# Cross-attention with a routed feed-forward: q and k kept apart, two heads on the row halves of TensorE

## Chip, cores and metric

The kernel runs on one core of one Trainium2 chip. The metric is device time in microseconds (us) of one execution; lower is better. All times below are of that core.

## What is computed

```python
x = x + tanh(g_xattn[0]) * xattn(layernorm(x), ctx, mask, W_q, W_k, W_v, W_o, b_o)
x = x + tanh(g_ffn[0]) * ffn(layernorm(x), W1, b1, W2, b2, Wr, br)
# xattn: 4 batches, 256 tokens, 256 context rows, 8 heads of 64
q, k, v = x @ W_q, ctx @ W_k, ctx @ W_v          # 128 -> 512, 96 -> 512
sim  = where(mask, q @ k.T * 64**-0.5, -max)
out  = softmax(sim) @ v @ W_o + b_o
# ffn: 8 experts, 128 -> 512 -> 128, each token to the argmax of softmax(x @ Wr + br)
for i in range(8):
    xi  = x * (indices == i)
    out = out + relu(xi @ W1[i] + b1[i]) @ W2[i] + b2[i]
```

## The kernel before

Everything stays in SBUF; each engine has its own instruction stream, written out by hand, and the streams meet at semaphores, so an engine's order is the order of its source. There are four stages: a start (loads, weights, the turned inputs), a loop over 16 pairs of heads (4 batches times 4 pairs), a router tail for the last batch, and the feed-forward over 15 tiles of 128 routed rows.

**The loop on TensorE.** Step t does, in this order: `scores(t)`, `queries(t + 5)`, `attend(t - 1)`, `scores_for_max(t + 4)`. Between them stand small uses of one shared PSUM bank, `bank_misc` (values, turned maxima, output projection, router logits and ranks), in an order that `misc_uses` gives. A product that must be accurate is done in three matmuls of rounded parts (`hi` by `hi`, `hi` by `lo`, `lo` by `hi`), in the format F32R; a plain F32 matmul shows as two instructions ("passes") in the profile.

Before the change W_q and W_k of a head are folded at the start into one matrix of 128x96 (`a_hi`, `a_lo`), so that `queries` gives, for two heads, a 96-row query of 512 columns (`q_hi`, `q_lo`) which meets the context itself (`ctx_hi`, `ctx_lo`). A 97th row carries the mask line in the first pass of scores (`ctx_mask`, L1069, four matmuls of 256 columns) and the negated row maxima in the second (L1099, six matmuls of 512 columns for a pair, L1099 to L1101). The row maxima go from VectorE (`row_max`, L734) through a transpose (`turn_max`) and a ScalarE copy (`keep_max`) to a DMA of SyncE that writes that 97th row.

**The other engines in a step.** ScalarE: `guess(t - 2)` (a first reciprocal through logarithm and exponential), two exponentials of 128x512 (L582), and the copy `keep_q`. VectorE: `row_max`, `normalise(t - 2)` (a Newton step and the product), `keep_q_lo` (L726), the residual and the routing of an earlier batch. GpSimd: the sum of the two key blocks (L440), constants, and the row DMAs.

The tiling of TensorE matters here. `attend` gives each head its own 64 columns of the array; `weights_product` (L1010) uses 64 rows of it for each head; all the rest takes the whole array.

## Time and profile before

| what | us |
|---|---|
| median of 3 runs (range) | 159.09 (158.76 to 159.76) |
| the profiled execution | 158.5 |
| its span, first to last instruction | 156.8 |
| start, until the first scores | 21.5 |
| loop, until the last `attend` | 80.2 |
| router tail and first tile load | 16.3 |
| feed-forward | 38.8 |

The profile is of one execution. Busy times are sums over an engine's instructions; an engine's matmuls overlap in their pipeline, so what a matmul costs is read from the distance between the starts of neighbours, not from its duration.

### The profile page before, as it was taken

Reading aid. Unit: us, or ns where it says so; the run is one execution under the profiler, and the core shown is the slowest. Engines: PE = TensorE matmul, PEld = TensorE weight load, DVE = VectorE, ACT = ScalarE, POOL = GpSimd, SP = SyncE. Lnnn points to the kernel's source line nnn. Section 1 sums busy time; section 2 is a strip of 40 time slices with the busy share of each in tenths; the row PEclk is TensorE's granted clock in tenths of the full one; section 3 lists DMA queues with packets and bytes.
Section 4 is the critical chain, followed back from the end, with each engine's and each line's share of the span. In section 5 each row is a group of like instructions: output and inputs, shape, how many; then the busy total and the mean of one; then the engine's idle time right before and its main releaser. Section 6 shows DMA issues by size and latency. Waiting matters only on the chain.

```text
span 156.8 us, 3216 instructions
## 1 busy us (share of the span) xinstructions
PE 143.6 (92%) x1046; PEld 118.7 (76%) x1046; DVE 91.6 (58%) x251; ACT 76.7 (49%) x191; POOL 71.0 (45%) x87
## 2 busy tenths in 40 slices
PE   5799999799999999999999999989787999999950
PEld 5578788577777787779766686677786999999940
DVE  0655995989767767648986378485930333333210
ACT  3137948358566365673346834311005566655710
POOL 4271845688793403332253522616500255544460
PEclk9999999999999999999999999999569999999996
DMA  4850100964919639379369350010135444000000
GB/s 130 212 150 14 37 5 3 327 176 162 302 51 313 191 99 312 98 191 298 86 184 286 95 178 2 0 67 35 70 101 136 119 113 124 26 24 29 16 4 0
DMA packets 20676, 18.67 MB, mean 119 GB/s; under 512 B 2708, under 2 KB 18816, under 8 KB 20660
## 3 DMA queue, kind: packets, MB, share of 16 engines
q1 hardware_dynamic: 18180, 16.09, 36.1%
q0 software_dynamic: 864, 1.58, 3.0%
q10 hardware_dynamic: 1616, 0.79, 2.1%
q8 instruction: 9, 0.15, 0.4%
q14 instruction: 7, 0.06, 0.1%
HBM read 8.10 MB, written 10.59 MB: 119 GB/s over the span
## 4 chain that ended last, share of the span: by engine, by line
PE 79%; DMA 7%; DVE 4%; POOL 3%; issue 3%; ACT 1%; SPq 0%; ACTq 0%; POOLq 0%
PE bank_pv L1117 9%; PE bank_s L1069 6%; PE bank_s L1099 5%; PE bank_s L1100 4%; PE bank_s L1101 4%; PE bank_s L1266 4%; PE bank_pv L1266 4%; PE bank_q L1282 4%; PE bank_misc L1282 4%; PE bank_pv L1121 4%; PE bank_misc L1130 3%; DMA wk_sb<-in_L_xattn_W_k_dram 3%; DMA routed<-rows,slot 2%; PE bank_q L1028 2%; DMA probs<-routed 2%
## 5 line engine op out<-in xcount | busy, mean ns | idle before, releaser
L440 POOL TENSOR_TENSOR p_sum<-probs 128x512 f32<-128x512 f32 x16 | 20.4, 1276 | 33.6 <-ACT probs L582 31.3
L582 ACT ACTIVATE probs<-bank_s,mask_bias 128x512 f32<-128x512 f32 x32 | 21.5, 682 | 8.4 <-PE bank_s L1101 8.4
L734 DVE TENSOR_REDUCE maxima<-bank_s 128x2 f32<-128x512 f32 x32 | 20.5, 683 | 2.3 <-PE bank_s L1069 2.1
L1117 PE MATMUL bank_pv<-probs,v_sb 128*64 128x256 f32 x128 | 17.3, 392 | 0.0
L499 POOL DMA_INDIRECT out_dram<-a_place,probs x7 | 7.5, 1065 | 16.6 <-DVE a_place L964 16.6
L960 DVE COPY w_tile<-w_sb 128x516 f32 x15 | 6.4, 429 | 13.2 <-issue 7.9
L632 ACT ACTIVATE xsT<-bank_s 128x128 f32<-128x128 f32 x15 | 4.1, 278 | 19.8 <-PE bank_s L1256 19.8
L1099 PE MATMUL bank_s<-q_hi,ctx_hi 97*128 97x512 f32 x32 | 13.6, 426 | 0.0
L726 DVE TENSOR_TENSOR q_lo<-bank_q,q_hi 96x512 fp32r<-96x512 f32 x13 | 8.9, 685 | 7.6 <-ACT q_hi L551 7.6
L1069 PEld LDWEIGHTS bank_s<-ctx_mask,q_hi 97*128 97x128 f32 x64 | 8.8, 189 | 5.7 <-issue 2.9
L1069 PE MATMUL bank_s<-ctx_mask,q_hi 97*128 97x256 f32 x64 | 12.0, 304 | 0.9 <-DVE maxima L734 0.8
L1100 PE MATMUL bank_s<-q_lo,ctx_hi 96*128 96x512 f32 x32 | 12.7, 397 | 0.0
L1101 PE MATMUL bank_s<-q_hi,ctx_lo 96*128 96x512 f32 x32 | 12.7, 395 | 0.0
L1117 PEld LDWEIGHTS bank_pv<-probs,v_sb 128*64 128x64 f32 x128 | 7.8, 136 | 4.8 <-issue 2.1
L590 ACT ACTIVATE r_ln<-bank_pv 128x256 f32<-128x256 f32 x16 | 6.0, 374 | 8.9 <-PE bank_pv L1121 8.9
L747 DVE SCALAR_TENSOR_TENSOR r_u<-r_t,r 128x256 f32<-128x256 f32 x16 | 9.9, 620 | 0.5
L499 POOL DMA_INDIRECT out_dram<-x_sb,rows x7 | 7.2, 1035 | 6.5 <-DVE x_sb L964 6.2
L641 ACT ACTIVATE a_place<-bank_s,w_tile 128x128 f32<-128x128 f32 x30 | 9.3, 366 | 0.9 <-PE bank_s L1266 0.9
L551 ACT ACTIVATE q_hi<-bank_q 96x512 fp32r<-96x512 f32 x13 | 7.7, 591 | 4.3 <-PE bank_q L1030 4.2
L1121 PE MATMUL bank_pv<-p_sum,ones_v 128*64 128x256 f32 x64 | 9.6, 379 | 0.0
L641 ACT ACTIVATE a_place<-bank_pv,w_tile 128x128 f32<-128x128 f32 x30 | 9.5, 381 | 0.0
L454 POOL DMA_INDIRECT routed<-rows,slot x8 | 8.1, 1017 | 3.0 <-issue 1.2
(220 smaller groups left out, 344.0 us busy)
## 6 DMA issues: line engine op xcount, KB each, us to landing
routed<-pad SPq DMA_DIRECT2D x13, 642.5 KB, 6.2
w_sb<-in_L_ffn_W_dram SPq DMA_DIRECT2D x4, 768.0 KB, 6.9
rows<-routed SPq DMA_DIRECT2D x8, 128.5 KB, 2.1
w_sb<-in_L_ffn_W_dram SPq DMA_DIRECT2D x2, 512.0 KB, 4.8
probs<-routed SPq DMA_DIRECT2D x6, 128.5 KB, 2.2
x_sb<-in_x_dram SPq DMA_DIRECT2D x2, 256.0 KB, 5.5
ctx_sb<-in_ctx_dram ACTq DMA_DIRECT2D x1, 384.0 KB, 7.8
wq_sb<-in_L_xattn_W_q_dram ACTq DMA_DIRECT2D x1, 256.0 KB, 3.1
```

Of the source, the lines that this page charges most:

```text
L440: pool.tensor_tensor(p_sum[:, n % 2, :], probs[:, n % 2, 0, :], probs[:, n % 2, 1, :], ALU.add)\
L499: pool.indirect_dma_start(out=out.rearrange("b n d -> (b n) d"), out_offset=token, in_=y_out(k), in_offset=None, bounds_check=T - 1, oob_i ...
L582: act.activation(probs[:, n % 2, jb, :], bank_s2[i % 2][:, :], ACT.Exp, bias=mask_bias[:, b * JB + jb:b * JB + jb + 1]).then_inc(s["exp_do ...
L641: ins = act.activation(hT[:, k % 2, i * P:(i + 1) * P], h_bank(k, half)[:, c * P:(c + 1) * P], ACT.Relu, bias=w1_tile[:, k % 2, F + i:F + ...
L734: dve.tensor_reduce(maxima[:, b, 2 * hp:2 * hp + 2, ib], bank_s1[n % 2][:, :].rearrange("p (h j) -> p h j", h=2), AX.X, ALU.max)\
L1069: mm = pe.matmul(bank_s1[n % 2][:, k * J:(k + 1) * J], q_hi[:, b % QB, at:at + P], ctx_mask[:, b * J:(b + 1) * J], start=True, stop=True)
L1099: pe.matmul(dst, ctx_hi[:, keys], q_hi[:, b % QB, cols], start=True, stop=False)
L1100: pe.matmul(dst, ctx_hi[0:C, keys], q_lo[:, m % QP, :], start=False, stop=False)
L1101: pe.matmul(dst, ctx_lo[:, keys], q_hi[0:C, b % QB, cols], start=False, stop=True)\
L1117: pe.matmul(dst[DH * k:DH * (k + 1), 0:S], v_sb[:, b % 2, jb, h * DH:(h + 1) * DH], probs[:, n % 2, jb, k * S:(k + 1) * S], start=(jb == 0 ...
L1121: mm = pe.matmul(dst[DH * k:DH * (k + 1), S:2 * S], ones_v[:, :], p_sum[:, n % 2, k * S:(k + 1) * S], start=True, stop=True)
L1266: mm = pe.matmul(h_bank(k, half)[:, c * P:(c + 1) * P], w1_tile[:, k % 2, i * P:(i + 1) * P], xsT[:, k % 2, :], start=True, stop=True)
```

## The change

1. The folded matrices go. `queries` now does q (128 rows: two heads of 64) and k (the same) into the two halves of one bank, three matmuls of 256 columns each; `qk_hi`, `qk_lo` hold both. The weights are split into parts from SBUF at the start (ScalarE and VectorE), and the transposes and products of the weights go.
2. Scores contract over 64 rows for each head: head 0 on rows 0 to 63 of the array, head 1 on rows 64 to 127, each head with a PSUM bank of its own (`banks_s1`, `banks_s2`). The mask line and the negated maxima are added by a matmul of their own with `first_rows`, of which one row per half is one.
3. `scores_for_max(t + 4)` moves behind `scores(t)`; the maxima of pairs 1 and 3 use the banks of the scores; `row_max` is one reduction over 1024 elements; each exponential reads both banks, after all scores of the pair.
4. GpSimd writes the mask line and zeroes; it no longer writes rows of ones nor the context's low part (VectorE does that).
5. The router bias is added on VectorE for batches 0 to 2 (a matmul before). `r0` has two buffers. Two short runs of matmuls that do no work of the result grow: 7 to 20 at the start, and 7 more ahead of the 14 before the first tile. The context comes in two loads, the first ahead of W_q.

The core of the diff:

```diff
-    WARM_UP = 7
+    WARM_UP = 20
...
             def row_max(m):
                 b, hp = divmod(m, HP)
-                for ib in range(IB):
-                    n = m * IB + ib
-                    dve.wait_ge(s["s1_ready"], n + 1)
-                    dve.tensor_reduce(maxima[:, b, 2 * hp:2 * hp + 2, ib],
-                                      bank_s1[n % 2][:, :].rearrange("p (h j) -> p h j", h=2), AX.X, ALU.max)\
-                       .then_inc(s["max_done"], 1)
+                dve.wait_ge(s["s1_ready"], 2 * (m + 1))
+                dve.tensor_reduce(maxima[:, b, 2 * hp:2 * hp + 2, :].rearrange("p h n -> p (h n)"),
+                                  banks_max(m)[:, :, :].rearrange("p k (n j) -> p (k n) j", n=IB), AX.X, ALU.max)\
+                   .then_inc(s["max_done"], 1)
...
             def queries(n):
...
-                for k in range(2):
-                    cols = slice((2 * hp + k) * C, (2 * hp + k + 1) * C)
-                    mm = three(q_bank(n)[0:C, k * S:(k + 1) * S], a_hi[:, cols], a_lo[:, cols],
-                               xT_hi[:, toks], xT_lo[:, toks])
-                mm.then_inc(s["qt_ready"], 1)
+                three(q_bank(n)[:, 0:S], wq_hi[:, pair], wq_lo[:, pair], xT_hi[:, toks], xT_lo[:, toks])
...
+                three(q_bank(n)[:, S:S + J], wk_hi[:, pair], wk_lo[:, pair], ctx_hi[:, keys], ctx_lo[:, keys])\
+                    .then_inc(s["qt_ready"], 1)
...
             def scores_for_max(m):
...
+                for k in range(2):
+                    pe.matmul(banks_max(m)[:, k, :], first_rows[HEADS[k], :], keys[HEADS[k], :, :].broadcast_to([DH, IB, J]),
+                              start=True, stop=False)
                 for ib in range(IB):
...
                     for k in range(2):
-                        at = (2 * hp + k) * S + ib * P
-                        mm = pe.matmul(bank_s1[n % 2][:, k * J:(k + 1) * J], q_hi[:, b % QB, at:at + P],
-                                       ctx_mask[:, b * J:(b + 1) * J], start=True, stop=True)
+                        mm = pe.matmul(banks_max(m)[:, k, ib * J:(ib + 1) * J], qk_hi[HEADS[k], m % QP, ib * P:(ib + 1) * P],
+                                       qk_hi[HEADS[k], m % QP, S:S + J], start=False, stop=(ib == IB - 1))
...
             def scores(m):
...
-                    pe.matmul(dst, ctx_hi[:, keys], q_hi[:, b % QB, cols], start=True, stop=False)
-                    pe.matmul(dst, ctx_hi[0:C, keys], q_lo[:, m % QP, :], start=False, stop=False)
-                    pe.matmul(dst, ctx_lo[:, keys], q_hi[0:C, b % QB, cols], start=False, stop=True)\
-                      .then_inc(s["s2_ready"], 1)
+                if m == 0:
+                    pe.wait_ge(s["max_done"], 4)
+                else:
+                    pe.wait_ge(s["exp_done"], JB * m)
+                for k in range(2):
+                    at = ((m % 2) * 2 + k) * S
+                    pe.matmul(banks_s2[:, k, :], first_rows[HEADS[k], :],
+                              neg_rows[HEADS[k], half_n % MAX_SLOTS, None, at:at + S].broadcast_to([DH, JB, S]),
+                              start=True, stop=False)
+                for w, q in ((qk_hi, qk_hi), (qk_hi, qk_lo), (qk_lo, qk_hi)):
+                    for jb in range(JB):
+                        for k in range(2):
+                            done = w is qk_lo and jb == JB - 1
+                            mm = pe.matmul(banks_s2[:, k, jb * S:(jb + 1) * S], w[HEADS[k], slot, S + jb * P:S + (jb + 1) * P],
+                                           q[HEADS[k], slot, 0:S], start=False, stop=done)
...
             def logits(b):
...
-                    pe.matmul(dst, xnT[:, k, :], wr_sb[:, :], start=True, stop=False)
-                    mm = pe.matmul(dst, ones_f[0:1, :], br_sb[:, :], start=False, stop=True)
+                    mm = pe.matmul(dst, xnT[:, k, :], wr_sb[:, :], start=True, stop=True)
...
+            for _ in range(KEEP_WARM // 2):
+
+                pe.matmul(bank_s2[1][:, P:2 * P], first_rows[:, :], first_rows[:, :], start=True, stop=True)
```

How the order of instructions changes, at three places (lines of each kernel's own source).

TensorE in the loop, from `attend(3)` to the scores of pair 5, before (`bank_misc<-ident,maxima` is `turn_max`):

```order
L1117 MATMUL bank_pv<-probs,v_sb 64x256 x4
L1121 MATMUL bank_pv<-p_sum,ones_v 64x256 x2
L1069 MATMUL bank_s_0<-ctx_mask,q_hi 128x256 x2
L1069 MATMUL bank_s_1<-ctx_mask,q_hi 128x256 x2
L1075 MATMUL bank_misc<-ident,maxima 8x128
L1099 MATMUL bank_s_0<-q_hi,ctx_hi 128x512
L1100 MATMUL bank_s_0<-q_lo,ctx_hi 128x512
L1101 MATMUL bank_s_0<-q_hi,ctx_lo 128x512
L1099 MATMUL bank_s_1<-q_hi,ctx_hi 128x512
L1100 MATMUL bank_s_1<-q_lo,ctx_hi 128x512
L1101 MATMUL bank_s_1<-q_hi,ctx_lo 128x512
```

and after, the same place (`banks_s` are both pairs of score banks):

```order
L1080 MATMUL bank_pv<-probs,v_sb 64x256 x4
L1084 MATMUL bank_pv<-p_sum,ones_v 64x256 x2
L1031 MATMUL bank_misc<-ident,maxima 8x128
L1055 MATMUL banks_s<-neg_rows,first_rows 128x512 x2
L1062 MATMUL banks_s<-qk_hi 128x256 x4
L1062 MATMUL banks_s<-qk_lo,qk_hi 128x256 x4
L1062 MATMUL banks_s<-qk_hi,qk_lo 128x256 x4
L1020 MATMUL banks_s<-mask_add,first_rows 128x512 x2
L1024 MATMUL banks_s<-qk_hi 128x256 x4
L976 MATMUL bank_q<-xT_hi,wq_hi 128x256
```

The matmuls for the maxima moved from behind `attend` to behind the scores, so that both kinds that use row halves stand together; `turn_max` now stands alone between the column halves of `attend` and the row halves of the scores.

TensorE at the start, before:

```order
L983 MATMUL bank_s_1<-ident 128x128 x7
L986 MATMUL bank_q<-ident,wq_sb 128x128 x4
L990 MATMUL bank_pv<-ident,wk_sb 128x96 x4
L1010 MATMUL bank_s_1<-wkT,wqT 128x96
L1010 MATMUL bank_q<-wkT,wqT 128x96
L996 MATMUL bank_s_0<-ident,rows 128x128 x4
L1010 MATMUL bank_pv<-wkT,wqT 128x96 x6
L1021 MATMUL bank_s_0<-ident,ctx_sb 96x128 x4
L1021 MATMUL bank_s_1<-ident,ctx_sb 96x128 x4
L1024 MATMUL bank_misc<-ident,mask_f 128x8
L1028 MATMUL bank_q<-xT_hi,a_hi 96x256
```

and after:

```order
L955 MATMUL banks_s<-ident 128x128 x20
L959 MATMUL banks_s<-ident,rows 128x128 x4
L969 MATMUL banks_s<-ident,ctx_sb 96x128 x8
L972 MATMUL bank_misc<-ident,mask_f 128x8
L976 MATMUL bank_q<-xT_hi,wq_hi 128x256
L977 MATMUL bank_q<-xT_lo,wq_hi 128x256
```

All work on the weights left TensorE, and the turned rows of x now stand right behind 20 idle matmuls.

VectorE from the mask to the maxima of pair 3, before (`mask_bias` is the last piece of the start):

```order
L694 SCALAR_TENSOR_TENSOR a_lo<-bank_pv,a_hi 128x3x96 x2
L718 TENSOR_SCALAR mask_bias<-bank_misc 128x8
L726 TENSOR_TENSOR q_lo<-bank_q,q_hi 96x512
L734 TENSOR_REDUCE maxima<-bank_s_0 128x2
L734 TENSOR_REDUCE maxima<-bank_s_1 128x2
L734 TENSOR_REDUCE maxima<-bank_s_0 128x2
L734 TENSOR_REDUCE maxima<-bank_s_1 128x2
L726 TENSOR_TENSOR q_lo<-bank_pv,q_hi 96x512 x2
```

and after, up to the maxima of pair 3:

```order
L675 TENSOR_TENSOR ctx_lo<-banks_s,ctx_hi 96x512 x2
L695 TENSOR_SCALAR mask_bias<-bank_misc 128x8
L702 TENSOR_TENSOR qk_lo<-bank_q,qk_hi 128x512
L708 TENSOR_REDUCE maxima<-banks_s 128x4 x2
L702 TENSOR_TENSOR qk_lo<-bank_pv,qk_hi 128x512 x2
L824 TENSOR_SCALAR ntg<-tg 128x1
L708 TENSOR_REDUCE maxima<-banks_s 128x4
L702 TENSOR_TENSOR qk_lo<-bank_q,qk_hi 128x512
L708 TENSOR_REDUCE maxima<-banks_s 128x4
```

The order of VectorE stays; the context's low part came to it, and a pair's two reductions became one. The first scores, which before waited only for the maxima of pairs 0 and 1, now wait for the last row here.

## Rows read from the trace of the kernel before

**Rows 1.** Page, part 4: the chain that ended last, by engine.
```profile
PE 79%; DMA 7%; DVE 4%; POOL 3%; issue 3%; ACT 1%; SPq 0%; ACTq 0%; POOLq 0%
```
**Rows 2.** Stretches: us; PE, PEld, DVE, ACT, POOL busy; granted clock; DMA share, GB/s.
```profile
21.50:101.70 80.20, 79.36 (x529) 59.45 (x527) 57.69 (x144) 44.88 (x92) 37.80 (x48) 1.00 0.57 164
...
109.70:116.50 6.80, 5.92 (x31) 5.83 (x32) 4.93 (x26) 0.00 (x0) 2.35 (x3) 0.50 0.20 65
116.60:118.00 1.40, 0.46 (x4) 0.26 (x3) 0.00 (x0) 0.00 (x0) 0.00 (x0) 1.00 0.72 200
```
**Rows 3.** Timeline of TensorE, loop step 5: start, duration, instruction, count.
```profile
45.00 0.49 PE L1099 MATMUL bank_s<-q_hi,ctx_hi 97*128 97x512 f32 x1
...
46.50 0.28 PE L1028 MATMUL bank_q<-xT_hi,a_hi 128*96 128x256 f32 x1
...
47.09 0.28 PE L1030 MATMUL bank_q<-xT_hi,a_lo 128*96 128x256 f32 x1
47.30 1.08 PE L1117 MATMUL bank_pv<-probs,v_sb 128*64 128x256 f32 x8
...
48.75 0.74 PE L1069 MATMUL bank_s<-ctx_mask,q_hi 97*128 97x256 f32 x4
49.33 0.40 PE L1099 MATMUL bank_s<-q_hi,ctx_hi 97*128 97x512 f32 x1
49.56 0.40 PE L1100 MATMUL bank_s<-q_lo,ctx_hi 96*128 96x512 f32 x1
```
**Rows 4.** Timeline of TensorE, the products of the weights at the start.
```profile
8.22 0.50 PE L1010 MATMUL bank_s<-wkT,wqT 64*128 64x96 f32 x1 [0.67 <-ACT wkT L513]
8.23 0.53 PE L1010 MATMUL bank_q<-wkT,wqT 64*128 64x96 f32 x1
...
9.94 1.60 PE L1010 MATMUL bank_pv<-wkT,wqT 64*128 64x96 f32 x12
11.47 0.87 PE L1021 MATMUL bank_s<-ident,ctx_sb 128*96 128x128 f32 x3
```
**Rows 5.** Timeline of the start, several engines (PEld is the load of weights).
```profile
1.57 3.06 PEld L983 LDWEIGHTS bank_s<-ident 128*128 128x128 f32 x14 [1.57 <-POOL ident L346]
...
7.25 1.11 DVE L687 TENSOR_SCALAR rows<-x_sb,moments,rstd 128x128 f32<-128x128 f32 x4 [0.65 <-POOL rstd L357]
...
10.05 0.60 ACT L524 ACTIVATE xT_hi<-bank_s 128x512 fp32r<-128x512 f32 x1 [0.69 <-PE bank_s L996]
...
15.44 0.75 PE L1069 MATMUL bank_s<-ctx_mask,q_hi 97*128 97x256 f32 x4
...
16.02 2.62 DVE L734 TENSOR_REDUCE maxima<-bank_s 128x2 f32<-128x512 f32 x4
...
21.62 0.40 PE L1099 MATMUL bank_s<-q_hi,ctx_hi 97*128 97x512 f32 x1
```
**Rows 6.** Timeline of TensorE, idle matmuls ahead of the first tile.
```profile
111.08 5.97 PE L1249 MATMUL bank_s<-ident 128*128 128x128 f32 x28
118.03 0.41 PE L1256 MATMUL bank_s<-ident,probs 128*128 128x128 f32 x2 [0.98 <-DMA probs<-routed]
```
**Rows 7.** Timeline of TensorE, sums over the experts in the tail.
```profile
105.49 1.93 PE L1231 MATMUL bank_q<-w_sb,others 128*8 128x128 f32 x64
107.36 0.38 PE L1202 MATMUL bank_s<-br_sb,ones_f 1*128 1x8 f32 x2
```
**Rows 8.** Page, part 5: the remainder of the queries on VectorE, loop instances.
```profile
L726 DVE TENSOR_TENSOR q_lo<-bank_q,q_hi 96x512 fp32r<-96x512 f32 x13 | 8.9, 685 | 7.6 <-ACT q_hi L551 7.6
```
**Rows 9.** Timeline, router logits of batch 2, the next `attend`, routing on VectorE.
```profile
98.95 0.39 PE L1148 MATMUL bank_misc<-wr_sb,xnT 128*128 128x8 f32 x2
...
100.21 1.08 PE L1117 MATMUL bank_pv<-probs,v_sb 128*64 128x256 f32 x8
...
100.53 0.17 DVE L781 TENSOR_TENSOR ties<-bank_misc,top 128x16 f32<-128x16 f32 x1
```
**Rows 10.** Timeline of TensorE, the matmuls for the maxima of pair 5.
```profile
29.54 1.01 PE L1069 MATMUL bank_s<-ctx_mask,q_hi 97*128 97x256 f32 x4 [0.81 <-DVE maxima L734]
```

More of the change, by code:

```diff
@@ L52, in gated_xattn_moe @@
     PAIRS = B * HP
-    WARM_UP = 7
+    WARM_UP = 20
+    MAX_SLOTS = 3
     KEEP_WARM = 14
@@ L207, in gated_xattn_moe @@
         ld_x = [sem(f"ld_x{g}") for g in range(G)]
-        row_set = [[sem(f"row_set{b}_{half}") for half in range(2)] for b in range(B)]
+        row_set = [sem(f"row_set{i}") for i in range(2 * B)]
         tile_loaded = [sem(f"tile_loaded{k}") for k in range(TILES)]
@@ L283, in _ @@
             sp.dma_start(wk_sb[:, :], w_k).then_inc(s["ld_wk"], 16)
-            sp.dma_start(mask_line_words[C:C + 1, :], mask.rearrange("(a b) j -> a (b j)", a=1)).then_inc(s["ld_mask_line"], 16)
+            sp.wait_ge(s["lines_zeroed"], 1)
+            for at in (0, DH):
+                sp.dma_start(mask_line_words[at:at + 1, :], mask.rearrange("(a b) j -> a (b j)", a=1))\
+                  .then_inc(s["ld_mask_line"], 16)
             sp.dma_start(mask_words[:, :], mask.rearrange("b (n p) -> (b n) p", p=P // 4)).then_inc(s["ld_mask_rows"], 16)
@@ L688, in norm_x, with keep_ctx_lo @@
                                       ALU.subtract, ALU.mult).then_inc(s["xn_ready"], 1)
[L690 to L697 removed]
+            def keep_ctx_lo(g):
+                cols = slice(g * 512, (g + 1) * 512)
+                dve.wait_ge(s["ctx_hi_kept"], g + 1)
+                dve.tensor_tensor(ctx_lo[:, cols], bank_s2[g][0:C, :], ctx_hi[:, cols], ALU.subtract)\
+                   .then_inc(s["ctx_lo_kept"], 1)
             def keep_x_lo(g, bk):
@@ L1000, in turn_later_x @@
                 turn_x(1, bank_misc).then_inc(s["misc_filled"], 1)
-            pe.wait_ge(s["wqT_kept"], 1)
-            pe.wait_ge(s["wkT_kept"], 1)
-            def weights_product(pairs):
-                for k in pairs:
-                    for g in range(2):
-                        part = slice(DH * g, DH * (g + 1))
-                        mm = pe.matmul(a_bank(g, FIRST if k == 0 else REST)[:, k * C:(k + 1) * C], wqT[part, k * P:(k + 1) * P],
-                                       wkT[part, k * C:(k + 1) * C], start=True, stop=True)
-                        if k in (0, HP - 1):
-                            mm.then_inc(s["a_ready"], 1)
-            weights_product([0])
             turn_x(0, bank_s1[0]).then_inc(s["x_turned"], 1)
-            weights_product(range(1, HP))
-            pe.wait_ge(s["ld_ctx"], 16)
             for g in range(2):
+                pe.wait_ge(s[f"ld_ctx{g}"], 16)
                 for k in range(4):
@@ L1177, in _ @@
             for t in range(-LEAD, PAIRS):
-                parts = {"scores": lambda: scores(t) if t >= 0 else None,
+                parts = {"scores": lambda: (scores(t) if t >= 0 else None, scores_for_max(t + LEAD - 1) if 0 <= t and t + LEAD - 1 < PAIRS else None),
                          "queries": lambda: queries(t + LEAD) if t + LEAD < PAIRS else None,
                          "attend": lambda: attend(t - 1) if t >= 1 else None,
-                         "maxima": lambda: scores_for_max(t + LEAD - 1) if 0 <= t + LEAD - 1 < PAIRS else None}
+                         "maxima": lambda: scores_for_max(t + LEAD - 1) if t < 0 and t + LEAD >= 1 else None}
                 if t == PAIRS - LEAD + 1:
@@ L1200, in turn_block @@
             def turn_block(i):
-                pe.matmul(bank_s2[i][:, 0:E], ones_f[0:1, :], br_sb[:, :], start=True, stop=False)
+                if i == 0:
+                    pe.wait_ge(s["ld_br"], 16)
+                    pe.wait_ge(s["pool_step"], consts[0])
+                pe.matmul(bank_s2[i][:, 0:E], ones_f[0:1, :], br_sb[0:1, :], start=True, stop=False)
                 pe.wait_ge(s["xn_ready"], NB + last * IB + i + 1)
```

242 lines of the change are left out of this document (105 added, 137 removed).

## The prediction

> **What bounds the kernel now.** I read the chain that ended last first: TensorE holds 79% of it, no other engine more than 4% [rows 1]. Then the stretches: in the loop, from the first scores to the end of the last `attend`, TensorE is busy 79.36 of 80.20 us, VectorE 57.69, ScalarE 44.88, GpSimd 37.80, at the full granted clock [rows 2]. So the loop is worth what its matmuls take, and the other engines have about a quarter of it to spare. Last, one step of the loop, start by start [rows 3]: the scores take 45.00 to 46.50, the queries to 47.30, `attend` to 48.75, the matmuls for the maxima to 49.33. The reader is to see there what a matmul costs in a stream: 512 columns .23 (49.33 to 49.56), 256 columns .118 (46.50 to 47.09 in five starts).
>
> I make the sum against the profiled execution, 158.5 us (span 156.8, and 1.7 around it); it lies .4% under the median of 159.09, and I move the difference to the median.
>
> **The scores on row halves.** Before, a pair costs six matmuls of 512 columns, 6 x .234 = 1.40. After, it is two of 512 and twelve of 256, issued alternately to rows 0 to 63 and rows 64 to 127. If two halves run side by side, these are one round of .234 and six rounds of .117, together .94; if not, 2 x .234 + 12 x .117 = 1.87. The trace shows halves of rows at one place: two products of the weights start .01 apart, and twelve passes, six pairs, go from 9.94 to 11.47 [rows 4], .25 a pair with the changes of shape at both ends. This is at the lower clock (the passes of the warm-up take 3.06 / 14 = .219 [rows 5], as those at a granted clock of .50 do in rows 6). A pass alone took .219 there, so two halves cost hardly more than one. Column parts show the same at full clock: 64 passes of 128 columns, four parts side by side, take 1.87 [rows 7], .117 for each four, where one pass of the warm-up would be .219 / 2 = .11; and `attend` puts twelve passes into 1.45 [rows 3]. I take side by side: -.47 for each pair, **-7.5 us** for 16. The maxima go from 4 x .117 = .47 to .234 + 2 x .117 = .47: nothing. The queries keep six matmuls of 256 columns: nothing.
>
> **Changes of shape.** Against this stands what a change between whole array, row halves and column halves costs. From the queries to `attend` the first start comes .21 after the last (47.09 to 47.30) instead of .12: +.09, and some .05 more at its second pair. From `attend` to the whole array: 12 passes at .105 end at 48.56, the next start is 48.75, +.2, and the four matmuls behind it take .58 instead of .47 [rows 3]: the first weights were not loaded ahead. So a change costs .1 to .2. Before, a step has two; after, three: column halves to row halves (about .1, since a matmul of 512 columns stands first and hides the second load), row halves to whole (.19), whole to column halves (.145), .44 against .355. That is +.09 in 16 steps, 1.4. In ten steps (2, 4, 6, 8 to 14) a small use of `bank_misc` follows `attend` and puts one whole-array matmul between the two halved shapes: +.15 each, 1.5. Together **+2.9 us**. Nothing in the trace shows row halves at full clock, so I bound it: at .05 for each of the 26 added changes 1.3, at .3 (the six pairs of rows 4 had 1.53 against 6 x .21, .27 for two changes at half clock, so .3 each is generous) 7.8. The Trainium skill has a rule that speaks against the change here: "TensorEngine Tiling (Array Packing)", section Tiling Modes, Key Properties, says that a change of mode, unlike a change of tile, drains the engine. Rows 3 agree that a change is paid; the rule gives no other sum than the rows do.
>
> **The start.** Before, the queries of pair 0 wait for folded weights, and the matmuls for the maxima start at 15.44, the first scores at about 21.5 [rows 5]. After, weights are split on ScalarE and VectorE while x is being normalised; normalised rows end at 8.36 as before (7.25 + 1.11 [rows 5]), since GpSimd's zeroing (3072 columns) fits into its wait for the variances. TensorE comes to the turns of x only after 40 passes of warm-up from about 1.9. If as much of this run goes at the lower clock as of the run from 111.08 (granted .50 up to 116.5, then 1.00 [rows 2, 6]), that is 25 passes at .219 and 15 at .11, done at 9.0; all at the lower clock, at 10.7. From there: turns .5, copy .6 [rows 5], remainder .69 [rows 8], the context's remainder .69, three matmuls and their pipeline .65, copy .6: the maxima matmuls start at 12.8, 2.6 earlier. But VectorE now sets the first scores. They share banks with the maxima of pairs 1 and 3, so they wait for four reductions, and three remainders lie between, in VectorE's order. A reduction of 512 is 2.62 / 4 = .655 [rows 5]; one of 1024 is no more than 1.31 and, since only a fixed part is saved, no less than 1.05; I take 1.2. From 13.5: 4 x 1.2 + 3 x .69 + .3 = 7.2, scores at 20.9. **-.6 us**; the bounds of the reduction give -1.2 to -.2, the clock up to +1.1.
>
> **The router bias.** The logits of a batch are eight passes from 98.95 to 100.21, 1.26 [rows 9]; four go. In three batches of the loop **-1.9 us**. VectorE pays one operation more, .17 and about .2 with its wait [rows 9]; only behind batch 2 does nothing cover it (the last `normalise` queues behind that routing): **+.2 us**.
>
> **Waits.** One goes: TensorE waited .81 for VectorE at 29.54 [rows 10], and the maxima of pair 5 now come earlier in the step. Two come. In step 0 the exponentials begin after all scores of the pair, with a value copy between them, and the scores of pair 1 wait for both; what lies behind on TensorE is only the values and one set of queries. In step 2 `turn_max` queues behind VectorE's copy of the later x, which now comes after a reduction that is released later. Each is bounded by nothing and by a stall like that of rows 10; I take .6 each. Net **+.4 us**. In the other steps the two exponentials have maxima, queries and `attend` (2.7 us) as cover. The second buffer of `r0` frees ScalarE from VectorE; VectorE is the later of the two in the tail, so I cost it at nothing, as I do the mask row on GpSimd (idle until TensorE has the first queries) and the second DMA of each maxima row (two steps of slack). The seven more idle matmuls fit into the .98 that TensorE waited at 118.03 [rows 6], since a clock that rises at the same time takes back most of them.
>
> **Sum.** -7.5 + 2.9 - .6 - 1.9 + .2 + .4 = **-6.5 us**: 152.0 for such an execution, **152.6** for the median.
>
> **Rivals.** (a) The halves do not run side by side. Each pair pays +.94 for scores and +.47 for maxima over my forecast, 22.6 in 16: 175 us. It is slower than before from the point where 29% of the overlap is lost (6.5 / 22.6). For it: no row shows F32R on row halves, nor 256 columns. Against it: rows 4 and 5.
> (b) They overlap in part, because a load of 128 weights does not hide behind a round of .117. Loads that stand bare give .157 for each pass (1.26 / 8 [rows 9]). Eight short rounds in a step at .157: +.32, 5.1 in all, 157.7. A page of the skill has an efficiency for this: "TensorE: Matmul & The Clock Gate", Part 3, measured 3.07 times for four row tiles, not four. By that ratio the 1.40 of scores and maxima would become 1.82, an estimate of 6.7 more and 159.3. The column parts of this trace come nearer to four: .117 for four passes of .11 [rows 7].
> (c) VectorE becomes the bound, or the changes of shape cost .3. VectorE's 57.69 fit into a loop of some 74 us, but its reduction now waits for matmuls that stand behind the scores, and in seven steps residual, normalisation or routing come on top. A stall like rows 10 in most of these: +4 to +5, 157.
> (d) More is gained: a change of shape is nearly free and the start's waits do not come, 149.5.
>
> **Chances.** My forecast, 151 to 155: .50. (d), below it: .12. (c) and costly changes, 155 to 157.5: .16. (b) and whatever ends within 1% of before (157.5 to 160.7; 1% is about what this measurement can tell from no change): .12. (a): .10. So faster .78, same .12, slower .10. The range leaves out (a) and the lowest part of (d), and ends inside (b): 149.5 to 158.5.
>
> **What the changed kernel's profile would show.** Right: pairs of matmuls of 256 columns that start some .01 apart and rounds of .12 on the lines of the scores; a loop step without extras near 3.9 where it was 4.33 (45.00 to 49.33); TensorE still busy over 95% of the loop; first scores near 20.9, with the last reduction as their releaser; logits in .63. Wrong: rounds of .23 (a) or .15 (b); TensorE waiting on reductions or remainders in most steps (c); a granted clock under 1.00 in the loop, which I count on nowhere; a second row DMA that the scores wait for; or idle matmuls at the start that end later than 10 us, with everything behind them later by as much.

## The result, and the profile after

The changed kernel takes **154.2 us** in the median (four executions, 153.7 to 157.0), the kernel before 158.9 in the runs beside it: a ratio of .969 (95% interval .962 to .977), 3% faster. The forecast was 152.6 us, in a range of 149.5 to 158.5. Some executions of a kernel ran longer than its others, mostly with a stretch of lower granted clock; medians and ranges below take in all of them, ratios with an interval only the others. The profiled execution is 153.7 us long (span 151.9), against the 158.5 (span 156.8) on which the forecast was worked out.

The page's chain that ended last, by engine, as in [rows 1], and then from part 5 the group of the reductions:

```profile
PE 73%; DVE 9%; DMA 9%; issue 3%; ACT 2%; POOL 2%; SPq 0%; ACTq 0%; POOLq 0%
...
L708 DVE TENSOR_REDUCE maxima<-banks_s 128x4 f32<-128x1024 f32 x16 | 19.6, 1223 | 10.7 <-PE banks_s L1024 10.5
```

TensorE's share fell from 79 to 73% and VectorE's rose from 4 to 9, mostly at the start (1.3 us of the chain before, 6.4 after): there the first scores now hang on VectorE's reductions. The stretch from the first scores to the last `attend`, as in [rows 2]:

```profile
21.05:96.10 75.05, 73.57 (x665) 54.85 (x665) 54.21 (x129) 44.73 (x91) 33.49 (x45) 1.00 0.61 176
```

The loop lasts 75.05 us where it was 80.20, at the full granted clock, and TensorE is still busy 98% of it: it bounds the kernel as before. Step 5 of the loop, the step of [rows 3], on TensorE (start, duration, instruction, count):

```profile
43.11 0.39 PE L1084 MATMUL bank_pv<-p_sum,ones_v 128*64 128x256 f32 x2
43.42 0.27 PE L1031 MATMUL bank_misc<-ident,maxima 128*8 128x128 f32 x1
43.63 0.50 PE L1055 MATMUL banks_s<-neg_rows,first_rows 64*128 64x512 f32 x2
43.96 0.40 PE L1062 MATMUL banks_s<-qk_hi 64*128 64x256 f32 x4
44.20 0.40 PE L1062 MATMUL banks_s<-qk_lo,qk_hi 64*128 64x256 f32 x4
44.44 0.40 PE L1062 MATMUL banks_s<-qk_hi,qk_lo 64*128 64x256 f32 x4
44.68 0.40 PE L1020 MATMUL banks_s<-mask_add,first_rows 64*128 64x512 f32 x2
44.91 0.40 PE L1024 MATMUL banks_s<-qk_hi 64*128 64x256 f32 x4
45.24 0.39 PE L976 MATMUL bank_q<-xT_hi,wq_hi 128*128 128x256 f32 x1
45.46 0.28 PE L977 MATMUL bank_q<-xT_lo,wq_hi 128*128 128x256 f32 x1
45.58 0.28 PE L978 MATMUL bank_q<-xT_hi,wq_lo 128*128 128x256 f32 x1
...
46.15 1.08 PE L1080 MATMUL bank_pv<-probs,v_sb 128*64 128x256 f32 x8
...
47.68 0.50 PE L1055 MATMUL banks_s<-neg_rows,first_rows 64*128 64x512 f32 x2
```

Read the starts. Four products on row halves take .24 (43.96, 44.20, 44.44), so two run at a time; single records of a later step show a pair starting at 48.016 and 48.019 and the next at 48.133. Then read what stands at each change of shape. Column halves to the whole array: 43.42 is .31 behind the last pair's start, where pairs in the stream stand .21 apart. Whole to row halves: .21 to 43.63, and then **.33** from there to 43.96, although the same two products of 512 columns in mid-stream (44.68 to 44.91) take .23. Row halves to whole: .33 from 44.91 for two rounds of .117, so .1 over; and the second product starts .22 behind the first (45.24 to 45.46) where the third starts .12 behind it. So each change is paid twice: at the first product, and again at the first weights behind it.

What TensorE waited for from 21 to 100 us (total, times, longest):

```profile
PE banks_s L1055 <- DVE maxima L708: 1.4, 1, 1.4
PE banks_s L1156 <- DVE a_place L722: 0.9, 1, 0.9
PE banks_s L1055 <- DMA neg_rows<-neg_max: 0.6, 1, 0.6
PE bank_misc L1031 <- DVE xT_lo L681: 0.5, 1, 0.5
PE banks_s L1055 <- ACT probs L563: 0.4, 1, 0.4
```

In this order these are the first scores (at 21.09), the tail behind the loop, the scores of pair 14, the maxima turned in step 2, and the scores of pair 1. The stall of [rows 10] is gone. The router logits of a batch go from 94.31 to 94.85, .54 for four passes, where [rows 9] had 1.26 for eight:

```profile
94.31 0.61 PE L1109 MATMUL bank_misc<-wr_sb,xnT 128*128 128x8 f32 x4
94.85 1.08 PE L1080 MATMUL bank_pv<-probs,v_sb 128*64 128x256 f32 x8
```

### The profile page after: what moved, and what is told of

It reads as the page before. It is cut to its first block, busy times and chain, and to the rows that moved or that the text cites. A ratio compares the mean times of both kernels' runs of the same rounds, so it can differ in the third digit from the quotient of the medians.

```text
span 151.9 us, 3521 instructions
## 1 busy us (share of the span) xinstructions
PE 136.2 (90%) x1203; PEld 112.5 (74%) x1203; DVE 89.9 (59%) x236; ACT 75.1 (49%) x185; POOL 65.4 (43%) x86
## 4 chain that ended last, share of the span: by engine, by line
PE 73%; DVE 9%; DMA 9%; issue 3%; ACT 2%; POOL 2%; SPq 0%; ACTq 0%; POOLq 0%
PE bank_pv L1080 9%; PE banks_s L1062 7%; PE banks_s L1232 5%; PE banks_s L1055 4%; PE bank_pv L1232 4%; PE bank_q L1248 4%; PE bank_misc L1248 4%; PE bank_misc L1093 4%; PE bank_pv L1084 4%; DMA wq_sb<-in_L_xattn_W_q_dram 3%; PE banks_s L1020 3%; PE banks_s L1024 3%; DVE maxima L708 2%; PE bank_misc L976 2%; PE bank_q L976 2%
## 5 line engine op out<-in xcount | busy, mean ns | idle before, releaser
L563 ACT ACTIVATE probs<-banks_s,mask_bias 128x512 f32<-128x512 f32 x32 | 21.3, 685 | 10.2 <-PE banks_s L1062 10.2
L708 DVE TENSOR_REDUCE maxima<-banks_s 128x4 f32<-128x1024 f32 x16 | 19.6, 1223 | 10.7 <-PE banks_s L1024 10.5
L533 ACT ACTIVATE qk_hi<-bank_q 128x512 fp32r<-128x512 f32 x13 | 7.8, 598 | 5.3 <-PE bank_q L978 5.2
L702 DVE TENSOR_TENSOR qk_lo<-bank_q,qk_hi 128x512 fp32r<-128x512 f32 x13 | 8.9, 687 | 2.4 <-ACT qk_hi L533 2.1
L1055 PE MATMUL banks_s<-neg_rows,first_rows 64*128 64x512 f32 x32 | 8.0, 493 | 2.4 <-DVE maxima L708 1.4
L621 ACT ACTIVATE a_place<-banks_s,w_tile 128x128 f32<-128x128 f32 x30 | 9.3, 366 | 0.9 <-PE banks_s L1232 0.9
L1232 PE MATMUL banks_s<-xsT,w_tile 128*128 128x128 f32 x60 | 9.3, 277 | 0.3 <-ACT xsT L612 0.3
L1232 PE MATMUL bank_pv<-xsT,w_tile 128*128 128x128 f32 x60 | 9.2, 275 | 0.0
L1248 PE MATMUL bank_misc<-w_sb,a_place 128*128 x64 | 8.5, 275 | 0.0
L717 DVE TENSOR_TENSOR r_t<-bank_pv,r 128x256 f32<-128x256 f32 x16 | 6.7, 416 | 2.7 <-ACT r L576 2.7
```

Of the source, the lines that this page charges most:

```text
L563: act.activation(probs[:, n % 2, jb, :].rearrange("p (k n) -> p k n", k=2), banks_s2[:, :, jb * S:(jb + 1) * S], ACT.Exp, bias=mask_bias[: ...
L621: ins = act.activation(hT[:, k % 2, i * P:(i + 1) * P], h_bank(k, half)[:, c * P:(c + 1) * P], ACT.Relu, bias=w1_tile[:, k % 2, F + i:F + ...
L708: dve.tensor_reduce(maxima[:, b, 2 * hp:2 * hp + 2, :].rearrange("p h n -> p (h n)"), banks_max(m)[:, :, :].rearrange("p k (n j) -> p (k n ...
L1055: pe.matmul(banks_s2[:, k, :], first_rows[HEADS[k], :], neg_rows[HEADS[k], half_n % MAX_SLOTS, None, at:at + S].broadcast_to([DH, JB, S]), ...
L1232: mm = pe.matmul(h_bank(k, half)[:, c * P:(c + 1) * P], w1_tile[:, k % 2, i * P:(i + 1) * P], xsT[:, k % 2, :], start=True, stop=True)
L1248: mm = pe.matmul(dst, hT[:, k % 2, c * P:(c + 1) * P], w2_sb[:, bass.ds(off + c * D, D)], start=False, stop=(c == FC - 1))
```

## The experiments

The theory: the gain is the two row halves side by side, and it is smaller than forecast because a change of shape costs about .2 us, not .1, and because of two waits that hang on where the small uses of `bank_misc` stand. The rivals: that the gain has other sources (shorter waits, the start), that the halves overlap for a reason that depends on the order, and that waits and not changes of shape ate the rest. All times below stand against 154.2 us for the changed kernel; a step runs from the start of its scores to the start of the next step's.

**1. Heads one after the other.** In scores and maxima all products of head 0 are issued ahead of those of head 1.

```diff
-                for ib in range(IB):
-                    for k in range(2):
+                for k in range(2):
+                    for ib in range(IB):
...
-                for w, q in (...):
-                    for jb in range(JB):
-                        for k in range(2):
+                for k in range(2):
+                    for w, q in (...):
+                        for jb in range(JB):
```

> The products of head 0 are all issued ahead of those of head 1, in the scores and in the first maxima (the mask products at the head of each stay in pairs). If two heads on row halves run side by side only because they alternate, each step loses six rounds of .117 in the scores and two in the maxima: +.94 us a step, some +15 us over 16 steps, so 168 to 170 us. If the gain of the change came from elsewhere (shorter waits, the start), the order of the heads hardly matters: 154 to 156 us.

Measured: 158.6 us, ratio 1.001 (.997 to 1.006) to the kernel before. Both expectations missed: +4.4, .3 a step. TensorE in this kernel's step 5:

```profile
45.49 0.40 PE L1062 MATMUL banks_s<-qk_hi 64*128 64x256 f32 x2
45.73 0.28 PE L1062 MATMUL banks_s<-qk_lo,qk_hi 64*128 64x256 f32 x1
45.73 0.38 PE L1062 MATMUL banks_s<-qk_hi 64*128 64x256 f32 x1
45.85 0.28 PE L1062 MATMUL banks_s<-qk_lo,qk_hi 64*128 64x256 f32 x1
```

At 45.73 head 0's third product and head 1's first (`qk_hi` alone) start together, though three products of head 0 still stand between them in the program. So the halves overlap without the alternation too, but not fully: the first products of head 0 and the last of head 1 run alone, .3 a step, and that takes back the whole gain of the change. How far ahead a product can be started stays open here.

**2. Ten products apart.** Scores and maxima of a step are merged and issued head by head: mask row, six products, mask, two products, for head 0 and then for head 1.

```diff
+                for k in range(2):
...
+                    pe.matmul(banks_s2[:, k, :], first_rows[HEADS[k], :],
...
+                    for w, q in ((qk_hi, qk_hi), (qk_hi, qk_lo), (qk_lo, qk_hi)):
+                        for jb in range(JB):
...
+                        pe.matmul(banks_max(n)[:, k, :], first_rows[HEADS[k], :],
...
+                        for ib in range(IB):
...
```

> Scores and maxima of a step are issued head by head: ten products on rows 0 to 63, then ten on rows 64 to 127. In the run with only the scores (and only the maxima) head by head, head 1's first product started right behind the start of the product four places ahead of it, and a step lost .3 us. If TensorE looks no more than about four products ahead, head 1 starts here with head 0's sixth product of 256 columns, .9 us after head 0's first of them, and a step loses about .9: 12 x .9 + 4 x .55 = +13 us, 167 us. If the two row halves are queues of their own without such a bound, the loss is .3 a step or less, as in that run: 158 to 159 us. If halves never overlapped unless they alternate, +1.4 a step: 176.

Measured: 167.4 to 174.2 us in four executions, the longer three at a mean granted clock of .93 to .95, the shortest at .975. In the profiled one, a long one, the clock is low from 22.2 to 39.3 us. From step 3 on, at the full clock, a step with maxima takes .86 to .97 more than in the changed kernel, and steps 12 and 14 .58 and .57. TensorE in step 8:

```profile
74.21 0.40 PE L1089 MATMUL banks_s<-qk_hi,qk_lo 64*128 64x256 f32 x2
74.34 0.50 PE L1083 MATMUL banks_s<-neg_rows,first_rows 64*128 64x512 f32 x1
74.45 0.39 PE L1094 MATMUL banks_s<-mask_add,first_rows 64*128 64x512 f32 x1
...
74.68 0.28 PE L1097 MATMUL banks_s<-qk_hi 64*128 64x256 f32 x1
```

Head 1's first product (74.34) starts right behind the start of head 0's sixth short one, with three of head 0's products (`mask_add` and two of L1097) still to come: four places ahead, as in experiment 1. So the theory's .9 a step stands, and a free choice among all that is queued falls. The Trainium skill, "TensorE: Matmul & The Clock Gate", Part 3, The mechanism, says that matmuls keep the program's order in start and end, with no reordering. This trace differs, and it decides: the product started at 74.34 stands behind that of 74.45 in the program, on the other row half.

**3. Nothing side by side.** As experiment 2, and head 1 waits until head 0's last product is done.

```diff
+                    if k == 1:
+                        pe.wait_ge(s["s1_ready"] if n < PAIRS else s["s2_ready"],
+                                   2 * (n if n < PAIRS else m) + 1)
```

> As the run with both heads' ten products one after the other, and in addition the first product of head 1 waits until the last one of head 0 is done, so that nothing can run side by side. By the theory that the gain of row halves is their running side by side, a step with maxima loses 1.4 us of rounds, .1 for a weight load that is not ahead and about .25 for the end of the last product and the wait, 12 x 1.75; a step without maxima .7 + .35, 4 x 1.05: +25 us, 179 us. If a row half alone ran faster than a whole array does (so that side by side is not what pays), less than +15: under 169 us.

Measured: 187.7 us (185.2 to 190.9), ratio 1.172 (1.165 to 1.179) to the kernel before. At the full clock a step with maxima takes 1.74 more than in the changed kernel (6.41 for 4.67, 6.62 for 4.88), the expected 1.75; steps 12 and 14 take 1.27 and 1.26 more. That is 12 x 1.74 + 4 x 1.26 = 25.9. The change from head 0 to head 1 in step 9:

```profile
87.22 0.40 PE L1099 MATMUL banks_s<-qk_hi 64*128 64x256 f32 x2
87.68 0.49 PE L1085 MATMUL banks_s<-neg_rows,first_rows 64*128 64x512 f32 x1
88.01 0.40 PE L1091 MATMUL banks_s<-qk_hi 64*128 64x256 f32 x2
```

From 87.22 to 87.68 is .46 for two products of .12, so about .2 for the end of head 0 and the wait; from there to 88.01 it is .33 in place of .23. Of the 1.74 this leaves 1.4 for rounds that no longer overlap (.94 of the 1.26 without maxima), some 21 us in 16 steps. The other 7 us lie in steps 0 and 1, where the granted clock is near .50, that is 1.2 GHz (clock: the third figure from the end):

```profile
22.00:26.00 4.00, 3.94 (x17) 3.18 (x16) 0.86 (x8) 0.69 (x1) 0.00 (x0) 0.55 0.00 0
...
30.00:40.00 10.00, 9.94 (x40) 7.36 (x40) 3.13 (x7) 2.09 (x4) 3.75 (x10) 0.53 0.67 198
```

Side by side is what pays: this kernel is 17% slower than before, and the lost rounds alone, as an estimate from the 21 us, would put it at 175 us, 10% slower.

**4. and 5. The price of a change of shape.** In steps 2 to 10 a spare product of 128 columns on the whole array, into a place that `attend` overwrites: once between the scores and the maxima (both on row halves), once behind the queries (already on the whole array). Each kernel has one of the two edits of the table of parts.

```diff
+            def spare(n):
+                if n >= 2:
+                    pe.wait_ge(s["norm_done"], n - 1)
+                pe.matmul(bank_pv[n % 2][:, S:S + P], first_rows[:, :], first_rows[:, :], start=True, stop=True)
...
-                parts = {"scores": lambda: (scores(t) if t >= 0 else None, scores_for_max(t + LEAD - 1) if ...
+                parts = {"scores": lambda: (scores(t) if t >= 0 else None, spare(t - 1) if spared else None, scores_for_max(t + LEAD - 1) if ...
...
-                         "queries": lambda: queries(t + LEAD) if t + LEAD < PAIRS else None,
+                         "queries": lambda: (queries(t + LEAD) if t + LEAD < PAIRS else None, spare(t - 1) if spared else None),
```

> In nine steps (2 to 10) a spare product of 128 columns on the whole array stands between the scores and the maxima, which are both on row halves: two more changes of shape a step. If a change costs about .2 us in all, nine times (.06 + .3 to .4) = +3.2 to +4.1 us: 157.4 to 158.3 us. By the .09 us a change that the prediction counted, nine times (.06 + .18) = +2.2: 156.4 us. If a change costs nothing that the waits would not hide, +.5: 154.7.

> The same nine spare products stand behind the queries, which are on the whole array too: no more changes of shape. Every theory expects nine times .05 to .07 = +.5 to +.6 us here: 154.7 us. What the kernel with the products apart takes beyond this one is the price of 18 changes.

Measured: 158.1 us apart (ratio to before .999, .995 to 1.004) and 155.2 beside (.979, .970 to .989). The second is .5 above its expectation; its step 13 is .36 longer than the changed kernel's, the wait for a DMA that experiment 8 is about. Step by step the two differ by .36 to .44 in each of the nine steps, .39 in the mean: **.19 us for one change**. Where it lies, in the kernel with the product apart:

```profile
57.13 0.40 PE L1062 MATMUL banks_s<-qk_hi,qk_lo 64*128 64x256 f32 x4
57.46 0.33 PE L1140 MATMUL bank_pv<-first_rows 128*128 128x128 f32 x1
57.71 0.50 PE L1020 MATMUL banks_s<-mask_add,first_rows 64*128 64x512 f32 x2
58.05 0.40 PE L1024 MATMUL banks_s<-qk_hi 64*128 64x256 f32 x4
```

From 57.13 to 57.46 is .33 for two rounds of .117; from the spare product to the mask .25 where 128 columns are .06; from the mask to the maxima .34 where it is .23 in a stream: .1 + .19 + .1 over. The .09 at which the prediction booked the added change of each step falls, and the idea that waits hide the change as well. The rule of the Trainium skill that the prediction weighed ("TensorEngine Tiling (Array Packing)", Tiling Modes, Key Properties: a change of mode drains the engine) agrees with these rows.

**6. and 7. Fewer changes.** In steps up to 10 the small uses of `bank_misc` move ahead of `attend`: the maxima are turned right behind the scores, and values, logits, project or x stand behind the queries. In step 12, which has no queries, only the turn moves.

```diff
+            late = "queries" if t + LEAD < PAIRS else "maxima"
...
-                uses += [("scores", ("values", b, 1)), ("maxima", ("max", b, 1))] if here else []
+                uses += [("scores", ("max", b, 1)), (late, ("values", b, 1))] if here else []
...
-                uses += [("scores", ("xnT", b - 2)), ("maxima", ("logits", b - 2))] if b >= 2 else []
+                uses += [("scores", ("xnT", b - 2)), (late, ("logits", b - 2))] if b >= 2 else []
...
-                uses += [("scores", ("project", b - 1) if done else ("x",))] if here else []
+                uses += [("queries" if b < 0 else "scores", ("max", b + 1, 0))] if ahead else []
+                uses += [(late if ahead else "scores", ("project", b - 1) if done else ("x",))] if here else []
...
-                uses += [("queries" if b < 0 else "maxima", ("max", b + 1, 0))] if ahead else []
```

> The trailing uses of the shared bank move ahead of attend: the maxima are turned right behind the scores, and values, logits, project and x behind the queries, so that in the seven steps before step 11 that had a whole-array product behind attend there is none. If a change of shape costs .2 to .3 us in all (the product behind it and the one after that), that is 1.4 to 2.1 us, and the two stalls that hang on the same order (x at step 2, .5 us; the row's DMA at step 14, .6 us) go with it: 151.0 to 152.5 us. If a change costs only the .09 us that the prediction counted, at most .6 us and the stalls: 152.8 to 153.5. If the shared bank is not emptied in time behind the queries, a new wait takes it all back: 154 or more.

Measured: 152.2 us, ratio .962 (.954 to .970) to before. Step 10 had a new wait, .8 for VectorE's remainder of the queries, behind the routing of a batch. The next kernel takes the logits on VectorE behind that remainder again:

> As the run with the shared bank's uses moved ahead of attend, but VectorE takes the logits behind the remainder of the queries, as in the changed kernel. In the earlier run step 10 took 6.83 where the changed kernel has 5.97, with .8 us of waiting for that remainder. If routing in front of it was the cause, the .8 goes: 151.3 us. If the products moved ahead were the cause, the time stays at 152.2.

Measured: **151.1 us**, ratio .957 (.951 to .962) to before, the fastest of all. Against the changed kernel steps 4, 6, 8, 9 and 10 gain .16 to .21 each, one change; step 0 gains .70, step 2 .66 and step 13 .64, where the three waits in the loop were. TensorE has none left between the first scores and the tail: it is busy 72.32 of the 72.45 us.

```profile
21.25:93.70 72.45, 72.32 (x666) 54.09 (x666) 56.27 (x132) 44.28 (x92) 33.80 (x45) 1.00 0.68 182
```

**8. The last row's DMA.** First, from the changed kernel, only the swap in step 12 (maxima turned ahead of `attend`, values behind it). Then also the weight loads of the experts, which share the queue with the rows, two halves earlier.

```diff
-                uses += [("scores", ("values", b, 1)), ("maxima", ("max", b, 1))] if here else []
+                uses += [("scores", ("values", b, 1)), ("maxima", ("max", b, 1))] if here and b < last else []
+                uses += [("scores", ("max", b, 1)), ("maxima", ("values", b, 1))] if b == last else []
...
-                    e = W_EXPERTS * (2 * b + half - (2 * B - w_loads))
-                    if e >= 0:
+                    e = W_EXPERTS * (2 * b + half - (2 * B - 2 - w_loads))
+                    if 0 <= e < E:
```

> The changed kernel, with one swap in step 12: the last maxima are turned ahead of attend and the values of the last batch behind it. The row's two DMAs are then issued some 1.1 us earlier, and the .6 us for which the scores of pair 14 waited for them should go; the number of changes of shape in step 12 stays: 153.6 us, and step 13 takes 3.5 us in place of 4.14. If the stall only moves (to the values, which come later, or to the exponentials), step 13 stays near 4.1 and the time at 154.2.

> As the run with the last row's maxima turned ahead of attend in step 12, whose row was issued 1.6 us earlier than in the changed kernel and yet landed later, so that the scores of pair 14 waited 2.7 us. The only other edit: the three pairs of weight loads (1.3 MB each, on the same queue as the rows) are issued two halves earlier, the last behind the row of half 5, so that none stands ahead of the last row. If the row waits for the loads ahead of it, no wait is left at step 14, step 13 takes 3.5 us, and the time is 153.6 us or a little less. If it is the row's own time from issue to landing, or the bandwidth of other traffic, the wait stays: 155 to 158 us. If an earlier row now collides with the loads, the same stall of .6 to 2.7 us shows at step 8, 10 or 12.

Measured: 157.4 us with the swap alone (155.4 to 158.9, ratio to before .987, .981 to .992), 163.1 with the loads earlier (1.024, 1.018 to 1.030). The first result is against both of its expectations; its profiled execution is the longest of six, and no trace shows how much of the stall the shorter ones had. In it the row was issued at 80.96 in place of 82.53, and the scores of pair 14 started at 88.69 in place of 86.27. What waited, in the changed kernel, in the one with the swap, and in the one with the earlier loads:

```profile
86.27 0.50 PE L1055 MATMUL banks_s<-neg_rows,first_rows 64*128 64x512 f32 x2 [0.58 <-DMA neg_rows<-neg_max]
```

```profile
88.69 0.80 PE L1056 MATMUL banks_s<-neg_rows,first_rows 64*128 64x512 f32 x2 [2.68 <-DMA neg_rows<-neg_max]
89.28 0.63 PE L1063 MATMUL banks_s<-qk_hi 64*128 64x256 f32 x4
89.71 0.63 PE L1063 MATMUL banks_s<-qk_lo,qk_hi 64*128 64x256 f32 x4
```

```profile
61.34 0.49 PE L1056 MATMUL banks_s<-neg_rows,first_rows 64*128 64x512 f32 x2 [2.53 <-DMA neg_rows<-neg_max]
...
75.49 0.79 PE L1056 MATMUL banks_s<-neg_rows,first_rows 64*128 64x512 f32 x2 [4.51 <-DMA neg_rows<-neg_max]
```

With the loads moved, the stall left pair 14 (step 13 takes 3.50) and came to pairs 8 and 10, whose rows are now issued behind loads, and larger; this is the third of the cases expected. SyncE's queue there:

```profile
59.94 1.28 SPq L313 DMA_DIRECT2D w_sb<-in_L_ffn_W_dram  x1
61.27 1.24 SPq L314 DMA_DIRECT2D w_sb<-in_L_ffn_W_dram  x1
66.62 4.12 SPq L327 DMA_DIRECT2D neg_rows<-neg_max  x2
```

So a row waits for the expert loads that were issued ahead of it. From first issue to landing, six of the changed kernel's eight rows take 2.4 to 2.6 us, its waited one 3.7, and the three waited ones of the other two kernels 6.9 to 8.8. Those three land .3, .4 and 1.5 us behind the last load ahead of them (at 60.97, 75.06 and 87.15). The rows that were waited for had been issued 4.1 to 6.4 us behind the last of a pair of loads (6.4 in the changed kernel: 82.53 behind 76.10); in the kernel of experiment 7 it is 8.5 (78.44 behind 69.95), and nothing waits. The wait goes along with the loads' own time: their median from issue to landing is 6.5 us in the changed kernel, 7.5 with the swap, 10.1 with the earlier loads. In the execution with the swap the load ahead landed at 87.15 where the changed kernel's landed at 83.20; why it took longer, and so why the row landed later although it was issued earlier, stays open. Rows on another engine's queue were not tried, so whether the place on the queue or the traffic of the loads (DMA share 1.14 from 82 to 86 us with the swap, .48 without) holds the row is not separated. Two of these stalls cost twice: behind the one at 88.69 four short products take .43 in place of .24, at a granted clock of .73 (86 to 90) and .77 (90 to 100), .50 from 87.8 to 94.7, and step 14 takes 7.78 in place of 5.09; behind the one at 75.49 it is the same (step 10 takes 8.19 in place of 5.97), behind the one at 61.34 it is not.

**9. The router's bias back on TensorE.**

```diff
-                    mm = pe.matmul(dst, xnT[:, k, :], wr_sb[:, :], start=True, stop=True)
+                    pe.matmul(dst, xnT[:, k, :], wr_sb[:, :], start=True, stop=False)
+                    mm = pe.matmul(dst, ones_f[0:1, :], br_sb[0:1, :], start=False, stop=True)
```

> The router's bias is a matmul of one row again in the three batches of the loop, four more products each, and the operation on VectorE goes. By the prediction's term (-1.9, +.2 at batch 2) this kernel is 1.7 us slower than the changed one: 155.9 us. By the changed kernel's trace, where the four products that are left take .54 and not .63, four more cost up to .72 a batch: +2.2, 156.3. If the time of these products was hidden behind VectorE, which has the routing to do after them, no difference: 154.2.

Measured: 155.7 us, ratio to before .985 (.978 to .992); +1.5, and +1.9 between the two profiled spans. Step 9 takes 5.41 in place of 4.69, step 13 only 4.69 in place of 4.14, since its wait for the row is .4 in place of .6. The term stands.

**10. Short warm-up.** `WARM_UP` 7 in place of 20, as before the change.

> Seven idle turns of the identity at the start in place of 20, as in the kernel before. By the prediction VectorE's four reductions set the first scores, and they start with the first maxima: a shorter warm-up would let the turns of x start at once but in a lower clock. If nothing but the wait for normalised rows sets the turns (they end at 8.36 in the forecast, the warm-up at 7.8 in the trace), the clock is all that matters: TensorE's products from 8 to 16 us at twice the time, first maxima about .7 to 1.5 later, 155 to 156 us. If the clock at the start doesn't matter, 154.2.

Measured: 154.4 to 158.6 us in four executions. In the profiled one the warm-up ends and TensorE waits 2.75 us for normalised rows; from there the products of 256 columns start .21 apart, twice the .12 of the changed kernel, and the first scores come at 25.85 in place of 21.09; the loop behind them is the same to .2 us in every step. So TensorE's pace at the start is what counts in this execution, and it paid more than twice what was expected for it; the shortest of the four, 154.4, paid nothing, and has no trace.

```profile
1.83 3.36 PE L955 MATMUL banks_s<-ident 128*128 128x128 f32 x14 [1.83 <-POOL ident L354]
7.93 1.25 PE L959 MATMUL banks_s<-ident,rows 128*128 128x128 f32 x4 [2.75 <-DVE rows L668]
...
11.64 0.41 PE L977 MATMUL bank_q<-xT_lo,wq_hi 128*128 128x256 f32 x1
11.85 0.41 PE L978 MATMUL bank_q<-xT_hi,wq_lo 128*128 128x256 f32 x1
```

**11. One buffer for the first guess.** `r0[:, 0, :]` in both places, and ScalarE waits for VectorE's use of the last guess.

```diff
-                if n >= 2:
-                    act.wait_ge(s["newton"], 2 * (n - 1))
+                if n >= 1:
+                    act.wait_ge(s["newton"], 2 * n)
```

> One buffer for the first guess of the reciprocal in place of two: ScalarE waits with the next guess until VectorE has used the last. The prediction costs the second buffer at nothing, as VectorE is the later of the two: 154.2 us, and no wait for VectorE on ScalarE's lines of over .3 us a step. If ScalarE, which now needs both exponentials after all scores, has no room for that wait, each step would lose some .2 to .3: 157 to 159 us.

Measured: 154.3 us; ScalarE waits .9 in all for VectorE there, in two places. Costing the second buffer at nothing was right.

## Why the prediction was right, and where it was not

The direction and the range held; the time came out 1.6 us above the forecast. Step by step:

**Scores on row halves, -7.5: right.** In step 5 pairs start .003 to .004 apart (forecast .01) and rounds take .114 to .12 (.117). Experiment 3 shows that this is the source: without it 187.7. Rival (a) falls (its "rows 4 and 5" should read rows 4 and 7, the column parts), and (b) too: no round takes .157. (c) falls as well: behind the first scores no wait of TensorE in the loop is for a reduction, and a change costs .2, not .3.

**Changes of shape, +2.9: the step that failed, in its size.** The prediction put .44 for a step with three changes; the trace has .10 + .10 (column to row halves and the weights behind), .09 + .105 (row halves to whole) and .09 + .05 (whole to column halves), about .54. Three quarters of the miss (.1 in 16 steps) are one sentence: "a matmul of 512 columns stands first and hides the second load". It does not, .333 against .234. Ten trailing uses of `bank_misc` at about .2 in place of .15 are the rest. Sixteen steps at +.19 (.54 less the .355 before) and ten uses at .2 are **+5.0**; 26 changes at the .19 of experiments 4 and 5 are 4.9. The bounds 1.3 and 7.8 held. This is also why a step without extras takes 3.97 (step 1) and not 3.9; in step 5, 4.05, the next scores start .08 later still, .39 behind the last pair in place of .31.

**The start, -.6: right.** First scores at 21.09 (forecast 20.9, before 21.62), released by the fourth reduction; a reduction takes 1.223 (forecast 1.2). Part of that is luck: the 40 passes end at 7.8 and not 9.0, but VectorE splits W_k and converts the mask from 8.4 to 10.1, ahead of the remainder of x, which the prediction had not counted, and the two errors cancel.

**The router bias, -1.9 and +.2: right.** .54 for a batch where .63 was forecast, -.72 in three batches is -2.2; undoing it costs 1.5 to 1.9. Of the 5.33 us gained at the end of the last `attend`, 4.99 are left at the projection: .34 lost, which I put down to the operation on VectorE and what follows it.

**Waits, +.4: .3 too little.** .81 goes; .4 and .5 come where .6 each was forecast; and .6 comes that the prediction had named only as a sign of error. It gave the row's second DMA "two steps of slack" and did not ask what stands ahead of it on its queue: steps 12 and 13 last no more than 7.8 us together, and loads of 1.3 MB go before it.

**Sum.** -7.5 + 5.0 - .5 - 2.2 + .3 + .7 = -4.2, against -4.9 between the spans. The .7 that is left lies mostly in steps 1, 9, 11 and 13, which gained .15 to .4 more than these terms give them, less .5 that step 0 lost beyond its wait of .4; its cause stays open.

## What to carry to other kernels

Row halves ran side by side in full here when the two streams were issued alternately; six products of one half ahead of the other cost .3 us a step, the whole gain. Count each change between whole array, row halves and column halves at .2 us (product and next weights), and order the small whole-array uses next to the other whole-array work: that was worth 2% here, with the waits that went along. A small DMA on which TensorE waits is costed with the large transfers issued ahead of it on its queue, not with its own size. And behind a wait TensorE's next products may run at half the clock (they did behind 2.7 and 4.5 us here, not behind 2.5), so a stall can cost more than itself.

## What the runs showed that was not expected

TensorE starts products on the idle row half ahead of up to three older ones for the busy half (experiments 1 and 2), and with more of one half in front it does not reach the other (.9 us a step). With the heads ten products apart or in series, the granted clock fell to .50 at 22.2 and 22.4 us, where the changed kernel keeps 1.00; TensorE had waited 1.4 to 1.5 us for the first scores in all three, and why only two of them fell stays open. And in the run with the short warm-up the products start at half the pace while the clock column of the profile reads 1.00 from 0 to 25 us:

```profile
12.00:16.00 4.00, 4.00 (x20) 3.45 (x19) 1.83 (x4) 1.20 (x2) 0.79 (x4) 1.00 0.00 0
```

The trace of this run has no record of the clock before 23.5 us, where products of 256 columns go from .21 apart to .11, and the column shows 1.00 where it has none; in the changed kernel the first record is at 4.7, in the kernel before at 14.1. Up to the first record the pace of the products tells the clock, not that column.
